# A graph network kernel: steps 2 and 3 of the start-up in a new order, with GpSimd's weight sums behind VectorE's

**Profiler page.** How to read it: one execution, slowest core, us unless ns; L and a number is a source line. 1 busy time by engine, 2 the same in 40 slices (tenths; PEclk the granted TensorE clock), 3 DMA queues, 4 the chain that set the end, 5 groups by cost and what they waited for, 6 DMA issues and landing times.

```text
span 511.6 us, 10659 instructions
## 1 busy us (share of the span) xinstructions
PE 492.2 (96%) x2951; PEld 445.0 (87%) x2951; DVE 428.3 (84%) x1077; ACT 421.8 (82%) x819; POOL 367.8 (72%) x369
## 2 busy tenths in 40 slices
PE   8987899999999999999999999999999999999992
PEld 4776779999999999999999999999999999999892
DVE  4897789888888888888898888889888888988877
ACT  4857678888888888888888888888988889897772
POOL 2776867777877777787777778777777887775535
PEclk9999999999999999999999999999999999999997
DMA  8211121111222111122221112222111222110111
GB/s 291 109 54 42 41 84 52 53 56 59 74 74 72 59 57 45 54 72 72 72 71 48 54 42 72 72 72 72 51 51 41 72 72 72 51 41 22 42 42 62
DMA packets 20261, 33.42 MB, mean 65 GB/s; under 512 B 2256, under 2 KB 6992, under 8 KB 20240
## 3 DMA queue, kind: packets, MB, share of 16 engines
q1 hardware_dynamic: 19872, 32.38, 19.5%
q10 hardware_dynamic: 288, 0.52, 0.3%
q0 software_dynamic: 80, 0.26, 0.1%
HBM read 24.77 MB, written 8.39 MB: 65 GB/s over the span
## 4 chain that ended last, share of the span: by engine, by line
PE 84%; DVE 7%; POOL 3%; ACT 2%; issue 2%; DMA 1%; POOLq 0%; ACTq 0%; DVEq 0%
PE y_bank L411 24%; PE alpha L411 24%; PE gamma L411 12%; PE p_bank L448 11%; PE beta L411 10%; PE t_bank L456 2%; DMA shared<-in_wdT 1%; PE t_bank L437 1%; DVE y_lo L1232 1%; POOL wo_lo L1796 1%; DVE bias_step L1398 1%; DVE masks L1209 0%; DVE y_lo L1308 0%; POOL x_lo L1840 0%; POOL x_f L1788 0%
## 5 line engine op out<-in xcount | busy, mean ns | idle before, releaser
L448 PE MATMUL p_bank<-y_hi,masks 128*128 128x256 f32 x256 | 67.2, 284 | 3.0 <-issue 2.2
L448 PE MATMUL p_bank<-y_lo,masks 128*128 128x256 f32 x256 | 66.5, 282 | 0.0
L1910 POOL TENSOR_TENSOR x_lo<-x_f,x_hi 128x1024 fp32r<-128x1024 f32 x27 | 65.0, 2407 | 1.2 <-ACT x_hi L1044 1.2
L1913 POOL TENSOR_TENSOR y_lo<-shared,y_hi 128x512 fp32r<-128x512 f32 x28 | 36.5, 1303 | 25.0 <-ACT y_hi L1067 25.0
L448 PEld LDWEIGHTS p_bank<-y_hi,masks 128*128 128x128 f32 x256 | 48.1, 188 | 7.0 <-issue 4.1
L1899 POOL TENSOR_TENSOR var_eps<-mean_var,ln_eps 128x2 f32<-128x2 f32 x27 | 5.3, 195 | 65.4 <-DVE mean_var L1512 65.4
L448 PEld LDWEIGHTS p_bank<-y_lo,masks 128*128 128x128 f32 x256 | 48.2, 188 | 1.3
L411 PE MATMUL y_bank<-wd_hi,x_hi 128*128 128x512 f32 x112 | 46.8, 418 | 0.2 <-ACT shared L1052 0.2
L1015 ACT ACTIVATE p_bank<-p_bank,ratio 128x256 f32<-128x256 f32 x112 | 45.2, 446 | 0.1
L411 PE MATMUL y_bank<-wd_lo,x_hi 128*128 128x512 f32 x112 | 44.3, 396 | 0.0
L411 PE MATMUL y_bank<-wd_hi,x_lo 128*128 128x512 f32 x112 | 44.1, 394 | 0.0
(11 more groups left out here) (317 smaller groups left out, 1789.3 us busy)
## 6 DMA issues: line engine op xcount, KB each, us to landing
x_f<-in_xT SPq DMA_DIRECT2D x32, 256.0 KB, 2.6
x_rows<-in_x SPq DMA_DIRECT2D x32, 256.0 KB, 2.6
out<-shared SPq DMA_DIRECT2D x31, 256.0 KB, 2.0
adj_in<-in_adjT SPq DMA_DIRECT2D x32, 128.0 KB, 2.0
shared<-in_wgT SPq DMA_DIRECT2D x2, 576.0 KB, 6.2
shared<-in_wdT ACTq DMA_DIRECT2D x2, 256.0 KB, 5.1
vec_rows<-in_vectors SPq DMA_DIRECT2D x1, 512.0 KB, 6.3
shared<-in_wgT SPq DMA_DIRECT2D x2, 192.0 KB, 7.0
```

The costliest lines, as they stand in the source:

```text
L448: last = nc.tensor.matmul(p_bank[:, b * H:(b + 1) * H], masks[:, k % 2, g, d, :], part[:, g, d * H:(d + 1) * H], start=first, stop=(part i ...
L1910: nc.gpsimd.tensor_tensor(*split_lo(x_lo[:, k % XRING, :, :], x_f[:, k % 2, :, :], x_hi[:, k % XRING, :, :])).then_inc(xlo_ready, 1)
L1913: nc.gpsimd.tensor_tensor(*split_lo(y_lo[:, EVEN, half(1)], u3_y[:, :], y_hi[:, EVEN, half(1)]))\
```

**Timings so far.**

| what | before |
|---|---|
| median of 3 runs | 513.74 us |
| the profiled execution: its time, its span | 513.44 us, 511.6 us |
| TensorE busy | 492.2 us (96%) |
| VectorE, ScalarE, GpSimd busy | 428.3, 421.8, 367.8 us (84%, 82%, 72%) |
| TensorE busy in 0-10, 10-20, 20-25 us | 8.08, 9.50, 4.84 us |
| in 25-30, 30-35, 35-40, 40-45 us | 4.81, 4.30, 3.94, 4.63 us |
| in 45-50, 50-55, 55-60, 60-65, 65-70 us | 4.14, 3.37, 3.98, 4.73, 4.75 us |
| in 70-80, 80-90, 90-100 us | 9.79, 10.00, 10.00 us |
| chain of work that ended last, by engine | TensorE 84%, VectorE 7%, GpSimd 3%, ScalarE 2% |
| granted TensorE clock | 1.00 in each of these stretches |

**Task.**

```python
labels = jnp.arange(1, D + 1, dtype=adj.dtype)
mask = (adj[None] == labels[:, None, None, None]).astype(dt)
weight = mask / (jnp.sum(mask, axis=-1, keepdims=True) + EPS)
agg = jnp.einsum('dbmn,bnh->bmdh', weight, hid).reshape(hid.shape[0], hid.shape[1], D * H)
out = jax.nn.relu(_linear(agg, Wd, bd))
r = jax.nn.sigmoid(_linear(out, Wri, bri) + _linear(hid, Wrh, brh))
z = jax.nn.sigmoid(_linear(out, Wzi, bzi) + _linear(hid, Wzh, bzh))
n = jnp.tanh(_linear(out, Wni, bni) + r * _linear(hid, Wnh, bnh))
out = (1.0 - z) * n + z * hid
mu = jnp.mean(out, axis=-1, keepdims=True)
var = jnp.var(out, axis=-1, keepdims=True)
return (out - mu) / jnp.sqrt(var + LN_EPS) * gamma + beta
```

**Patch.** The lists of all engines in steps 2 and 3 are rewritten. Shown are the parts that move work; the rest takes conditions out that are constant for i = 2 and i = 3. The order of the weight sums in the products becomes T2, T1, T3, T4. The evicted gates `c_sb` lie elsewhere in the shared buffer, so that they may be written while the weights' sums are still under way. The four blocks of Wd are loaded by other queues.

```diff
-ASKED = (B11, B21, B12, B22, T1, T2, T3, T4)
+ASKED = (B11, B21, B12, B22, T2, T1, T3, T4)
...
-        u2_sb, u3_sb = later(0, 1), later(512, 1)
-        c_sb = later(1024, 4).rearrange("p (g j f) -> p g j f", g=2, j=2)
+        c_sb = later(0, 8).rearrange("p (g h j f) -> p g h j f", g=2, h=2, j=2)[:, :, 0, :, :]
+        u2_sb, u3_sb = later(1024, 1), later(1536, 1)
...
@@ SyncE, ScalarE, GpSimd: loads of Wd @@
-            load_wd(sp, 0, 0)
+            load_wd(sp, 1, 0)
...
-            load_wd(act, 1, 0)
-            load_wd(act, 1, 1)
+            load_wd(act, 0, 0)
+            load_wd(act, 0, 1)
...
-            load_wd(pool, 0, 1)
+            load_wd(pool, 1, 1)
...
@@ TensorE, step 2 @@
-                    from_x((ODD, 1), 4).then_inc(p7_done, 1)
                     p_part(2, 0, True)
                     y(1, 1)
+                    from_x((ODD, 1), 4).then_inc(p7_done, 1)
                     from_o((ODD, 1), 4).then_inc(p3_done, 1)
...
@@ TensorE, step 3 (as it is after) @@
+                y(0, 0)
+                product(alpha, A11, B11).then_inc(p1_done, 1)
+                p_part(i - 1, 1, True)
+                y(0, 1)
+                product(beta, A12, B21).then_inc(p2_done, 1)
+                transposed()
+                product(alpha, S2, T2).then_inc(p6_done, 1)
+                p_part(i, 0, False)
+                y(1, 0)
+                product(gamma, S1, T1).then_inc(p5_done, 1)
+                product(alpha, S3, T3).then_inc(p7_done, 1)
+                p_part(i, 0, True)
+                y(1, 1)
+                product(alpha, A22, T4).then_inc(p4_done, 1)
+                product(gamma, S4, B22).then_inc(p3_done, 1)
+                p_part(i, 1, False)
+                count(i + 1)
...
@@ ScalarE, step 2 (as it is after, from the seeds of gamma and beta on) @@
+                    y_high(0, 1)
+                    x_high()
+                    relu_blocks()
+                    weights_d(T1, 2)
+                    nc.scalar.activation(mix[:, :], half_bias[:, :], ACT.Copy).then_inc(mix_seeded, 1)
+                    act.wait_ge(p4_done, 1)
+                    evict(EVEN, 0, alpha, c21_ready)
+                    scale(2, 0)
+                    round_sums()
+                    y_high(1, 0)
...
+                    evict(EVEN, 1, gamma, c22_ready)
+                    y_high(1, 1)
...
                     for w in SUMS:
                         weights_o(w)
+                    scale(2, 1)
+                    return
@@ ScalarE, step 3 (as it is after, its first part) @@
+                y_high(0, 0)
+                weights_x(T2)
+                evict(ODD, 0, beta, c11_ready)
...
+                nc.scalar.activation(beta[:, :], alpha[:, :], ACT.Copy).then_inc(beta_seeded, 1)
+                evict(ODD, 1, mix, c12_ready)
+                weights_x(T1)
+                y_high(0, 1)
+                weights_x(T3)
+                weights_d(T2, 3)
+                weights_x(T4)
...
@@ VectorE, step 2 (as it is after) @@
+                    y_low(0, 0)
+                    weights_t(T3, 1)
+                    sum_labels(1, 1)
+                    count_all(2)
+                    next_masks()
+                    nc.vector.tensor_tensor(bias_step[:, :], half_bias[:, :], vec_rows[:, 0:512], ALU.subtract)\
+                        .then_inc(bias_ready, 1)
+                    y_low(0, 1)
+                    relu_sums()
+                    weights_t(T1, 2)
+                    for w in (T1, T3, T2, T4):
+                        weights_sum(w)
                     y_low(1, 0)
+                    y_low(1, 1)
+                    sum_labels(2, 0)
+                    return
...
@@ GpSimd, step 2 @@
-                    pool.wait_ge(wdt_ready, 2)
-                    wd_sum(wd_sum_of[T2], f_block[B22], wd_sum_of[T1])
-                    pool.wait_ge(wdt_sum, 3)
-                    wd_sum(wd_sum_of[T4], f_block[B21], wd_sum_of[T2])
-                    pool.wait_ge(masks_ready, 4 * D)
+                    sum_blocks(3, up, 32)
+                    split_x()
                     pool.wait_ge(wx_sum, 4)
                     nc.gpsimd.tensor_tensor(wo_f[:, T1, :], wo_f[:, B12, :], wo_f[:, B11, :], ALU.subtract)\
                         .then_inc(wo_sum, 1)
...
+                    split_o_sums()
+                    weights_o(T2)
                     weights_o(T1)
+                    pool.wait_ge(wdt_ready, 2)
+                    wd_sum(wd_sum_of[T2], f_block[B22], wd_sum_of[T1])
                     weights_o(T3)
+                    pool.wait_ge(wdt_sum, 3)
+                    wd_sum(wd_sum_of[T4], f_block[B21], wd_sum_of[T2])
+                    return
@@ GpSimd, step 3 (as it is after, its first part) @@
+                weights_o(T4)
+                sum_blocks(4, up, 48)
+                split_x()
```

More of the change, by code:

```diff
@@ L617, in step @@
                 y(0, 0)
[L618 to L627, removed]
@@ L628, in step @@
-                y(0, 1)
[L629 to L636, removed]
-                y(1, 0)
-                if has_pair(q):
-                    pe.wait_ge(u2_ready, up(q))
-                    product(alpha, S3, T3).then_inc(p7_done, 1)
@@ L641, in step @@
-                if has_pair(i):
-                    p_part(i, 0, True)
-                y(1, 1)
[L644 to L652, removed]
+                pe.wait_ge(alpha_loaded, up(q + 1))
@@ new lines, in step @@
+                product(alpha, A11, B11).then_inc(p1_done, 1)
+                p_part(i - 1, 1, True)
+                y(0, 1)
+                pe.wait_ge(beta_seeded, up(q + 1))
+                product(beta, A12, B21).then_inc(p2_done, 1)
+                transposed()
+                pe.wait_ge(xslo1_ready, 1)
+                product(alpha, S2, T2).then_inc(p6_done, 1)
+                p_part(i, 0, False)
+                y(1, 0)
+                pe.wait_ge(gamma_loaded, up(q + 1))
+                product(gamma, S1, T1).then_inc(p5_done, 1)
@@ L654, in fast_step @@
+                pe.wait_ge(u2_ready, up(q))
+                product(alpha, S3, T3).then_inc(p7_done, 1)
+                p_part(i, 0, True)
+                y(1, 1)
+                pe.wait_ge(u3_ready, up(q))
+                product(alpha, A22, T4).then_inc(p4_done, 1)
+                pe.wait_ge(c22_ready, up(q + 1))
+                product(gamma, S4, B22).then_inc(p3_done, 1)
+                p_part(i, 1, False)
+                count(i + 1)
             def fast_step(i, up):
@@ L890, in scale, with x_high, relu_blocks, round_sums @@
                                              scale=ratio[:, k % 2, g, b:b + 1]).then_inc(p_scaled, 1)
+                def x_high():
+                    k = i + 1
+                    act.wait_ge(xsum_ready, up(3 * k, 3))
+                    nc.scalar.activation(x_hi[:, k % XRING, :, :], x_f[:, k % 2, :, :], ACT.Copy).then_inc(xhi_ready, 1)
+                def relu_blocks():
+                    act.wait_ge(t_done, up(i))
+                    nc.scalar.activation(o_hi[:, (i - 1) % 2, 0:3, :],
+                                         t_bank[:, N:4 * N].rearrange("p (b n) -> p b n", b=3), ACT.Relu)\
+                        .then_inc(ohi_ready, 1)
+                    act.wait_ge(osum_ready, up(4 * (i - 1), 4))
+                    nc.scalar.activation(o_sums[:, A21, :], t_bank[:, 0:N], ACT.Relu).then_inc(relu_ready, 1)
+                def round_sums():
+                    act.wait_ge(osum_ready, up(4 * i, 4))
+                    nc.scalar.activation(o_hi[:, (i - 1) % 2, 3:7, :], o_sums[:, 1:5, :], ACT.Copy).then_inc(oshi_ready, 1)
+                def evict(g, j, src, signal):
+                    nc.scalar.activation(c_sb[:, g, j, :], src[:, :], ACT.Copy).then_inc(signal, 1)
                 if i == HEAD:
@@ L910, in step @@
[L910 to L992, removed]
@@ L993, in step @@
-                act.wait_ge(p4_done, up(q + 1))
-                if q >= 1:
-                    act.wait_ge(pre_ready, up(q))
-                    act.wait_ge(rz_ready, up(q))
-                nc.scalar.activation(c_sb[:, 0, 0, :], alpha[:, :], ACT.Copy).then_inc(c21_ready, 1)
-                act.wait_ge(c21_ready, up(i - 1))
-                nc.scalar.activation(alpha[:, :], vec_rows[:, 0:512], ACT.Copy).then_inc(alpha_loaded, 1)
-                if i == HEAD:
-                    scale(i, 1)
+                    y_high(0, 1)
@@ new lines, in step @@
+                    x_high()
[7 more added lines that the diff above has]
+                    y_high(1, 0)
+                    act.wait_ge(c21_ready, 1)
+                    nc.scalar.activation(alpha[:, :], vec_rows[:, 0:512], ACT.Copy).then_inc(alpha_loaded, 1)
@@ L1002, in step @@
+                    act.wait_ge(p6_done, 1)
+                    evict(EVEN, 1, gamma, c22_ready)
+                    y_high(1, 1)
+                    act.wait_ge(bias_ready, 1)
+                    act.wait_ge(c22_ready, 1)
```

(191 more changed lines are left out.)

85 lines of the change are left out of this document (removed).

**Forecast.** TensorE was taken to bound the kernel, busy 492.2 of 511.6 us. Terms: 5.55 + 0.9 - 2.0 = 4.45 us saved, giving 509.3 us, range 507.3 to 511.7.

**Outcome.** New time over old: 0.9977, so close to no change.

The kernel after takes 512.43 us (median of 12 runs, 511.98 to 513.89) beside 513.66 us for the kernel before in the same measurement. The ratio is 0.9977, 95% interval 0.9967 to 0.9986: about 1.2 us less, faster by a little more than 0.2%. The forecast was 509.3 us, range 507.3 to 511.7.

The account below looks back on a forecast made before the run.

Parts of the forecast that it names:

- What is saved there stays saved, because no later stage has slack on TensorE to swallow it.: Time saved in TensorE's waits of steps 2 and 3 lasts to the end, TensorE having no gap worth naming from 80 us.
- The five gaps, 5.55 us: TensorE's five largest gaps in steps 2 and 3 (0.70, 1.05, 0.87, 1.79, 1.14 us) go, saving 5.55 us.
- The weight sums: With GpSimd at rest, VectorE's four gate weight sums take about 2.4 us and GpSimd's four come some 3 us earlier.
- The start, 0.9 us: At the start, early wd blocks on ScalarE's own queue cut its 1.09 us wait; 0.9 us counted as saved.
- 2 us charged for new small waits: 1 us of new waiting at step 3's label product, plus 1 us for small waits appearing as old ones go.
- The strongest way to a slower end: Late VectorE sums delay GpSimd, ScalarE's rounding and scaling, and TensorE: about 515.5 us; chance of slower 0.06.

**Why the prediction was wrong.**

**The main cause.** TensorE did get the time that was forecast, and more: it ended the gate product A22 T4 in step 3 at 58.46 us where it had ended it at 64.50, 6.04 us earlier, and the forecast saving was 4.45 us. Nearly all of it was lost from the very next product on, S4 B22. TensorE waited 3.76 us there for an eviction that stands behind four label masks in VectorE's list, because in the new order these masks ran beside GpSimd's work and took 4.15 us, where they take 0.89 us with GpSimd at rest. The wait took 3.61 us of the lead; the products behind it, at a granted clock of 0.50, took 1.85 us more; 0.57 us was left at the gate product S1 T1 of step 4.

Right behind lies a second limit, a chain of ScalarE, GpSimd and VectorE work that step 4 needs: from ScalarE's rounding of x of pair 4 (56.52 us before, 56.43 after) over GpSimd's split, the mixing and the norm statistics to GpSimd's block sums of pair 5 (ended at 70.29 us before, at 68.76 after), which ScalarE then rounds. In the change these sums ended 0.85 us before ScalarE came to round them, so the masks and the slow clock, and not the chain, held step 4 there. But with the masks moved away alone the wait at S4 B22 fell to 0.50 us and the kernel still took 0.9984 of before, because TensorE then waited 4.21 us for the chain and ran at a granted clock of 0.50 behind that wait. With two links of the chain moved as well it took 0.9917 of before, 4.3 us less. A saving of the size forecast was there, then; two limits one behind the other hid it.

**"What is saved there stays saved, because no later stage has slack on TensorE to swallow it."** This step failed, and with it the 2 us for new waits (below). TensorE's full rows from 80 us on say that a delay there isn't made up. They don't say that an earlier arrival is kept: the other engines must come earlier too. From S1 T1 of step 4 on the sentence does hold: the lead there is 0.57 us and at the end 0.58 (513.44 - 512.86 us, the profiled executions), and with both limits moved 4.49 and 4.46 us. In the 17 us ahead of it it doesn't. The profile before had the answer in its chain of waits, the work that ended last:

```profile
69.82 0.47 POOL x_f L1792
...
70.32 0.57 ACT x_hi L1044
...
72.41 0.96 PE y_bank L411 x3
```

From 25 to 72 us that chain runs through VectorE, ScalarE and GpSimd, and TensorE's products come back into it only with the last row. I read the gaps on TensorE and priced each by its own releaser, and never asked which chain sets the start of step 4 once the gaps are gone.

**The five gaps, 5.55 us.** The five longest waits of TensorE in steps 2 and 3 were to go. Right: four are gone and one is 0.32 us.

**The weight sums.** VectorE's sums of the gate weights were to get shorter with GpSimd at rest. Right: the four took 2.20 us (estimate 2.4), and GpSimd's began 42.54 - 39.04 = 3.50 us earlier (estimate some 3). With GpSimd's wait for VectorE taken out alone, the four took 5.25 us, TensorE waited 2.65 us in step 2, and the kernel took 1.0019 of before. What the wait is worth in time stays open, as TensorE lost its lead in that run only later, in a wait of 4.94 us for the chain and at the slow clock behind it.

**The start, 0.9 us.** ScalarE was to wait less for the first blocks of Wd. Nearly right: its three roundings began 1.31 us earlier, and step 2's label product 0.77 us.

**2 us charged for new small waits.** Mis-sized by what was left out. The small ones (0.32, 0.33 and 0.58 us) come to 1.23 us. The large one, 3.76 us at the masks, wasn't priced, and neither was the 1.85 us at the slow clock behind it, although the effect that caused them stood in the trace before:

```profile
31.12 1.70 DVE L1209 TENSOR_SCALAR masks<-adj_in 128x256 fp32r<-128x256 int32 x4
...
34.60 2.65 DVE L1398 TENSOR_TENSOR bias_step<-half_bias,vec_rows 128x512 f32<-128x512 f32 x1
```

The four masks of step 2 took 1.70 us there, beside GpSimd's block sums, and one VectorE instruction that reads two tensors in SBUF took 2.65 us beside GpSimd's 2.38 us split of x. In the new order that instruction runs ahead of the split and takes 0.68 us; the masks of step 3 run beside a split instead. That GpSimd's work stretched the masks is shown, not only argued: with GpSimd's split held back until after the eviction, and VectorE's order unchanged, they took 0.89 us. The Trainium skill, page "SBUF — State Buffer", section "Who interferes with whom", says that VectorE and GpSimd share a pair of ports and that of two contending instructions the one that issues second "fully blocks". The trace agrees: one mask, 279 ns when free, began just behind GpSimd's split, took 2475 ns and ended some 0.1 us after it.

**TensorE's clock.** Not in the forecast. Once TensorE had stood still, the granted clock read 0.50 from 61 to 67 us, the 1.2 GHz level, and the product behind the wait took 2.29 us where it had taken 1.31. The Trainium skill, page "TensorE: Matmul & The Clock Gate", section "What's actually happening", gives two states, 1.2 and 2.4 GHz, and the throttled one as the default that activity lifts; the rows agree as to the two levels, with readings between 0.50 and 1.00 only in the stretches of 1 us around a change. In the change it cost little in the end: with TensorE kept busy through the wait the clock stayed at 1.00 and the kernel took 0.9965 of before against 0.9977, which the intervals don't tell apart, since the chain held TensorE anyway. With the masks moved away alone it cost more: behind the 4.21 us wait for the chain TensorE took 5.35 us from the product that had waited to S1 T1, where it takes 3.34 us in the change. No run kept the clock up there.

**The strongest way to a slower end**, late weight sums that keep ScalarE from the scaling and TensorE from the label product behind it, didn't come about: TensorE waited 0.33 us there, where 1 us was charged.

**What to carry to other kernels.**

A gap on the busiest engine is worth its length only if the next thing that engine needs also comes earlier. Before adding up gaps, follow the chain that sets the next stage's start on the other engines, and see whether the change moves its first link; here it moved by 0.09 us. Behind every limit that is taken away look for the next one: moving the masks alone brought nothing over the change that the intervals show. When lists are reordered, write down which instructions of VectorE and GpSimd now run side by side: a 0.9 us group became 4.15 us, and four sums that took 2.20 us while GpSimd waited took 5.25 us without that wait.

**What the runs showed of the hardware that was not expected.**

A single VectorE mask instruction that writes 128x256 from one SBUF operand took 279 ns when free and 2475 ns when it came just after the start of a 2.37 us GpSimd instruction. And the granted clock fell to the 1.2 GHz level not only after one wait of 3.76 us or more (in the change, and in the runs with waits of 4.21, 4.94 and 5.45 us), but, with masks and block sums moved, also after several short waits in a row, the longest 1.61 us; the kernel before had single waits of up to 1.79 us in steps 2 and 3 with the clock at 1.00.
